# Every engine's order of steps placed anew in a decoder layer of three stages

## The diff under test

All five lists are written anew. Each holds the same steps as before: 792 for PE, 415 for ACT, 646 for DVE, 154 for POOL, 88 for the queue. Their order and the banks of the PE steps differ; nothing else in the file does. The start of each list, and for PE the stretch around the last `b_mrow`:

```diff
@@ -61,244 +61,245 @@
 
 ORDER = {
     "PE": """
-        0.a_proj:K/A 0.a_proj:V/B 0.a_proj:0/C 0.a_proj:1/D 0.a_turn:K/E 0.a_proj:2/F 0.a_proj:3/G 0.a_turn:0/A
-        0.a_turn:1/B 0.a_max:0:0/C 0.a_max:0:1/D 0.a_max:0:2/F 0.a_max:0:3/G 0.b_ct/E 0.a_max:1:0/A 0.a_mrow:0/C
-        0.a_max:1:1/D 0.a_max:1:2/F 0.a_max:1:3/G 1.a_proj:K/C 0.a_scores:0:0:0/B 0.a_scores:0:0:1/A
-        0.a_scores:0:1:0/D 0.a_mrow:1/F 0.a_scores:0:1:1/E 0.a_turn:2/G 0.a_pv:0:0/B 0.a_pv:0:1/C 0.a_max:2:0/F
...
-        7.b_maxc:0/F 7.b_turn:k/A 7.b_maxc:1/D 5.c_expert:2/G 5.c_expert:3/F 5.c_expert:4/E 7.b_max:0/B 7.b_max:1/A
-        7.b_max:2/D 7.b_max:3/B 5.c_expert:5/A 7.b_mrow/D 5.c_expert:6/B 5.c_expert:7/D 7.b_scores:0:0/C
-        7.b_scores:0:1/G 7.b_scores:0:2/F 6.c_x2t/E 7.b_pv:0/C 7.b_scores:1:0/G 7.b_scores:1:1/A 6.c_gate/F
...
+        0.a_proj:K/A 0.a_proj:V/B 0.a_proj:0/C 0.a_turn:K/D 0.a_proj:1/E 0.a_proj:2/F 0.a_proj:3/G 0.a_turn:0/A
+        0.a_turn:1/B 0.a_max:0:0/C 0.a_max:0:1/E 0.a_max:0:2/D 0.a_max:0:3/F 0.b_ct/G 0.a_max:1:0/A 0.a_max:1:1/C
+        0.a_max:1:2/E 0.a_max:1:3/D 0.a_mrow:0/F 1.a_proj:K/A 0.a_mrow:1/F 0.a_scores:0:0:0/C 0.a_scores:0:0:1/E
+        0.a_scores:0:1:0/D 0.a_scores:0:1:1/G 0.a_pv:0:0/F 0.a_turn:2/B 0.a_pv:0:1/C 0.b_cproj/E 0.a_max:2:0/A
...
+        5.c_expert:3/C 7.b_maxc:0/A 7.b_maxc:1/B 5.c_expert:4/G 5.c_expert:5/F 7.b_max:0/A 7.b_max:1/D 7.b_max:2/B
+        7.b_max:3/A 5.c_expert:6/D 5.c_expert:7/B 7.b_mrow/A 6.c_x2t/E 7.b_scores:0:0/C 7.b_scores:0:1/A
+        7.b_scores:0:2/G 6.c_gate/F 7.b_pv:0/E 6.c_expert:0/D 7.b_scores:1:0/B 7.b_scores:1:1/C 7.b_scores:1:2/A
...
     "ACT": """
-        0.a_xhi 0.w_high:0 0.w_high:1 0.w_high:2 0.w_high:3 0.a_val 0.a_hi:K 0.w_high:4 0.a_hi:0 0.w_high:5 0.a_hi:1
-        1.a_xhi 0.w_high:6 0.a_neg:0 0.w_high:7 0.b_chi 0.w_high:8 0.a_exp:0:0:0 0.w_high:9 0.a_neg:1 0.a_exp:0:0:1
...
+        0.a_xhi 0.w_high:0 0.w_high:1 0.w_high:2 0.a_val 0.w_high:3 0.a_hi:K 0.w_high:4 1.a_xhi 0.a_hi:0 0.a_hi:1
+        0.w_high:5 0.w_high:6 0.a_neg:0 0.w_high:7 0.w_high:8 0.b_chi 0.a_neg:1 0.a_exp:0:0:0 0.a_exp:0:0:1
+        0.a_exp:0:1:0 0.a_exp:0:1:1 0.w_high:9 0.w_gate 0.a_hi:2 0.w_high:10 0.a_othi:0 0.a_exp:1:0:0 0.w_high:11
...
     "DVE": """
-        0.w_lo:0 0.w_lo:1 0.w_lo:2 0.a_rope:K 0.w_lo:3 0.a_rope:0 0.a_rope:1 0.b_cln 0.a_rope:2 0.a_rope:3 0.a_lo:K
-        0.b_cn 0.a_lo:0 0.a_mx:0:0 0.a_mx:0:1 0.a_mx:0:2 0.a_mx:0:3 0.a_lo:1 0.a_mx:1:0 0.a_mx:1:1 0.a_mx:1:2
-        0.a_mx:1:3 1.a_rope:K 0.w_lo:8 0.w_lo:9 0.a_div:0:0 0.a_lo:2 0.a_div:0:1 0.a_mx:2:0 0.a_mx:2:1 0.a_mx:2:2
...
+        0.w_lo:0 0.w_lo:1 0.w_lo:2 0.a_rope:K 0.b_cln 0.w_lo:3 0.a_rope:0 0.a_rope:1 0.a_lo:K 0.a_rope:2 0.a_rope:3
+        0.b_cn 0.a_lo:0 0.a_mx:0:0 0.a_mx:0:1 0.a_mx:0:2 0.a_mx:0:3 0.a_mx:1:0 0.a_mx:1:1 0.a_mx:1:2 0.a_mx:1:3
+        0.a_lo:1 1.a_rope:K 0.w_lo:8 0.w_lo:9 0.a_div:0:0 0.a_div:0:1 0.a_lo:2 0.a_mx:2:0 0.a_otlo:0 0.a_mx:2:1
...
     "POOL": """
-        0.fills 0.a_xlo 0.a_rot:K 0.a_bias 0.a_rot:0 0.a_rot:1 0.b_crs 0.a_rot:2 0.w_plo:4 0.a_rot:3 0.w_plo:5 1.a_xlo
+        0.fills 0.a_xlo 0.a_bias 0.a_rot:K 0.b_crs 0.a_rot:0 0.a_rot:1 0.w_plo:4 0.a_rot:2 0.a_rot:3 1.a_xlo 0.w_plo:5
...
+        0.fills 0.a_xlo 0.a_bias 0.a_rot:K 0.b_crs 0.a_rot:0 0.a_rot:1 0.w_plo:4 0.a_rot:2 0.a_rot:3 1.a_xlo 0.w_plo:5
         0.w_plo:6 0.w_plo:7 0.b_clo 1.a_rot:K 0.w_plo:10 0.w_plo:11 0.w_plo:12 0.w_plo:13 0.b_ones 0.b_cri 1.a_rot:0
...
     "SP": """
-        0.a_ldx 0.w_load:0 0.w_load:1 0.w_load:2 0.w_load:3 0.consts 0.a_ldn 0.gains 0.b_ldc 0.w_load:4 0.w_load:5
-        1.a_ldx 0.w_load:6 0.w_load:7 0.w_load:8 1.b_ldc 0.w_load:9 0.a_row:0 2.a_ldx 0.w_load:10 0.a_row:1
...
+        0.a_ldx 0.a_ldn 0.w_load:0 0.w_load:1 0.w_load:2 0.gains 0.consts 0.w_load:3 0.b_ldc 1.a_ldx 0.w_load:4
+        0.w_load:5 0.w_load:6 0.w_load:7 0.w_load:8 1.b_ldc 2.a_ldx 0.a_row:0 0.w_load:9 0.a_row:1 0.w_load:10
+        0.w_load:11 0.w_load:12 0.w_load:13 0.a_row:2 0.a_row:3 1.a_ldn 1.a_row:0 3.a_ldx 1.a_row:1 1.a_row:2
...
```

More of the change, by code:

```diff
@@ new lines @@
+        0.a_scores:3:1:0/D 0.a_ot:2/B 0.a_scores:3:1:1/G 0.a_pv:3:0/C 0.a_wo:2 0.a_pv:3:1/A 0.b_cturn/E 1.a_proj:V/F
+        0.a_ot:3/D 1.a_proj:0/G 1.a_proj:1/B 0.a_wo:3 1.a_proj:2/C 1.a_turn:0/A 1.a_turn:1/F 1.a_proj:3/E
+        1.a_max:0:0/D 1.a_max:0:1/G 1.a_max:0:2/B 1.a_max:0:3/C 1.a_max:1:0/E 1.a_max:1:1/D 1.a_mrow:0/G 1.a_max:1:2/B
+        1.a_max:1:3/C 2.a_proj:K/E 1.a_scores:0:0:0/G 1.a_scores:0:0:1/A 1.a_scores:0:1:0/F 1.a_scores:0:1:1/D
+        1.a_pv:0:0/G 1.a_turn:2/A 1.a_pv:0:1/E 0.b_zt/F 1.a_mrow:1/D 1.a_ot:0/B 1.a_max:2:0/C 1.a_max:2:1/G
@@ new lines @@
+        1.a_max:2:2/E 1.a_max:2:3/D 1.a_scores:1:0:0/A 1.a_scores:1:0:1/F 1.a_scores:1:1:0/C 1.a_scores:1:1:1/G
+        1.a_pv:1:0/B 1.a_mrow:2/A 1.a_turn:3/E 1.a_wo:0 2.a_turn:K/F 1.a_pv:1:1/D 1.a_max:3:0/C 1.a_max:3:1/G
+        1.a_max:3:2/A 1.a_max:3:3/B 1.a_scores:2:0:0/E 0.b_proj:q/D 0.b_proj:k/C 0.b_proj:v/E 1.a_ot:1/G
+        1.a_scores:2:0:1/F 1.a_scores:2:1:0/A 1.a_scores:2:1:1/E 1.a_mrow:3/B 0.b_turn:q/D 1.a_pv:2:0/F 0.b_turn:k/G
+        1.a_pv:2:1/A 0.b_maxc:0/E 0.b_maxc:1/C 1.a_wo:1 1.a_scores:3:0:0/F 1.a_ot:2/B 1.a_scores:3:0:1/D
@@ new lines @@
+        1.a_scores:3:1:0/E 1.a_scores:3:1:1/A 0.b_max:0/F 1.a_pv:3:0/G 1.a_pv:3:1/D 0.b_max:1/C 2.a_proj:V/E
+        2.a_proj:0/A 0.b_max:2/B 0.b_max:3/F 2.a_proj:1/G 2.a_proj:2/D 2.a_turn:0/C 2.a_proj:3/E 0.b_mrow/A 1.a_wo:2
+        2.a_max:0:0/B 1.a_ot:3/F 2.a_max:0:1/G 2.a_max:0:2/D 2.a_max:0:3/E 2.a_turn:1/A 3.a_proj:K/C 0.b_scores:0:0/B
+        0.b_scores:0:1/F 0.b_scores:0:2/G 2.a_max:1:0/D 1.a_wo:3 2.a_mrow:0/C 0.b_pv:0/B 2.a_max:1:1/F
+        2.a_scores:0:0:0/E 2.a_scores:0:0:1/G 0.b_scores:1:0/D 2.a_max:1:2/C 2.a_scores:0:1:0/A 2.a_pv:0:0/B
@@ new lines @@
+        2.a_scores:0:1:1/E 0.b_scores:1:1/F 0.b_scores:1:2/G 2.a_turn:2/D 2.a_max:1:3/C 2.a_pv:0:1/A 2.a_mrow:1/B
+        0.b_pv:1/E 2.a_max:2:0/F 1.b_ct/G 2.a_max:2:1/C 2.a_scores:1:0:0/A 0.b_ot/B 2.a_scores:1:0:1/D
+        2.a_scores:1:1:0/E 2.a_max:2:2/F 2.a_max:2:3/G 2.a_scores:1:1:1/C 2.a_ot:0/A 2.a_turn:3/D 3.a_turn:K/E
+        2.a_mrow:2/F 2.a_pv:1:0/G 2.a_wo:0 0.b_wo/C 2.a_max:3:0/B 1.b_zt/A 2.a_max:3:1/G 2.a_max:3:2/D 2.a_max:3:3/F
+        1.b_cproj/C 2.a_pv:1:1/E 1.b_proj:q/A 2.a_ot:1/B 2.a_mrow:3/G 2.a_scores:2:0:0/D 1.b_proj:k/F
@@ new lines @@
+        2.a_scores:2:0:1/E 2.a_wo:1 0.c_x2t/G 1.b_cturn/D 2.a_pv:2:0/B 1.b_turn:q/C 0.c_gate/E 2.a_scores:2:1:0/A
+        2.a_scores:2:1:1/G 0.c_expert:0/B 0.c_expert:1/D 1.b_maxc:0/A 1.b_maxc:1/G 1.b_proj:v/E 2.a_pv:2:1/C
+        0.c_expert:2/A 0.c_expert:3/E 1.b_turn:k/B 2.a_scores:3:0:0/F 2.a_scores:3:0:1/D 2.a_scores:3:1:0/C
+        2.a_scores:3:1:1/A 0.c_expert:4/G 0.c_expert:5/E 0.c_expert:6/F 1.b_max:0/D 0.c_expert:7/C 2.a_ot:2/B
+        1.b_max:1/A 1.b_max:2/G 1.b_max:3/E 2.a_pv:3:0/F 2.a_pv:3:1/D 1.b_mrow/C 3.a_proj:V/A 3.a_proj:0/G
@@ new lines @@
+        3.a_proj:1/E 3.a_proj:2/F 3.a_proj:3/C 3.a_turn:0/B 3.a_turn:1/D 2.a_wo:2 1.b_scores:0:0/A 1.b_scores:0:1/G
+        1.b_scores:0:2/E 3.a_max:0:0/F 3.a_max:0:1/C 3.a_max:0:2/B 3.a_max:0:3/F 3.a_max:1:0/C 4.a_proj:K/A
+        3.a_mrow:0/B 3.a_max:1:1/G 3.a_max:1:2/E 3.a_max:1:3/F 1.b_pv:0/C 3.a_scores:0:0:0/B 3.a_scores:0:0:1/D
+        3.a_mrow:1/G 3.a_scores:0:1:0/E 3.a_scores:0:1:1/F 1.b_scores:1:0/A 3.a_turn:2/B 1.b_scores:1:1/C
+        1.b_scores:1:2/D 2.a_ot:3/G 3.a_pv:0:0/E 3.a_pv:0:1/F 3.a_max:2:0/A 3.a_scores:1:0:0/C 3.a_scores:1:0:1/D
@@ new lines @@
+        3.a_scores:1:1:0/B 3.a_scores:1:1:1/E 3.a_max:2:1/G 3.a_turn:3/A 3.a_max:2:2/C 3.a_max:2:3/F 4.a_turn:K/D
+        1.b_pv:1/B 3.a_max:3:0/E 3.a_mrow:2/G 3.a_max:3:1/C 3.a_max:3:2/F 2.a_wo:3 3.a_max:3:3/A 3.a_ot:0/E 2.b_ct/G
+        3.a_pv:1:0/C 3.a_mrow:3/F 3.a_pv:1:1/D 1.b_ot/A 3.a_wo:0 3.a_scores:2:0:0/G 3.a_ot:1/E 3.a_scores:2:0:1/F
+        3.a_scores:2:1:0/B 3.a_scores:2:1:1/C 3.a_pv:2:0/D 3.a_pv:2:1/A 3.a_wo:1 3.a_scores:3:0:0/G 3.a_ot:2/F
+        3.a_scores:3:0:1/E 3.a_scores:3:1:0/B 3.a_scores:3:1:1/C 3.a_pv:3:0/D 3.a_pv:3:1/A 3.a_wo:2 4.a_proj:V/G
@@ new lines @@
+        3.a_ot:3/E 4.a_proj:0/F 4.a_proj:1/B 3.a_wo:3 4.a_proj:2/C 4.a_turn:0/D 4.a_proj:3/A 4.a_turn:1/G 2.b_cproj/E
+        4.a_max:0:0/F 4.a_max:0:1/B 4.a_max:0:2/C 4.a_max:0:3/A 1.b_wo/D 4.a_max:1:0/F 4.a_max:1:1/B 4.a_max:1:2/G
+        4.a_max:1:3/C 4.a_mrow:0/A 2.b_zt/F 5.a_proj:K/A 4.a_mrow:1/B 4.a_scores:0:0:0/G 4.a_scores:0:0:1/C
+        4.a_scores:0:1:0/F 4.a_scores:0:1:1/B 4.a_pv:0:0/D 4.a_turn:2/G 4.a_pv:0:1/C 2.b_proj:q/A 4.a_ot:0/F
+        4.a_scores:1:0:0/E 4.a_max:2:0/B 4.a_max:2:1/D 4.a_scores:1:0:1/C 4.a_scores:1:1:0/G 4.a_scores:1:1:1/E
@@ new lines @@
+        4.a_wo:0 4.a_pv:1:0/F 4.a_turn:3/C 4.a_max:2:2/B 4.a_pv:1:1/G 4.a_max:2:3/E 2.b_proj:k/D 4.a_ot:1/F
+        4.a_max:3:0/B 4.a_mrow:2/G 4.a_max:3:1/E 4.a_max:3:2/C 4.a_max:3:3/G 2.b_proj:v/B 4.a_wo:1 4.a_scores:2:0:0/F
+        4.a_mrow:3/E 4.a_scores:2:0:1/C 4.a_scores:2:1:0/B 4.a_scores:2:1:1/G 1.c_x2t/F 4.a_pv:2:0/E 4.a_pv:2:1/C
```

(88 more changed lines are left out.)

296 lines of the change are left out of this document (82 added, 214 removed).

## The program it belongs to

```python
def _L0_attn_ref(x, Wq, Wkv, Wo, bo):
    ...
    q = q * cos + _rotate_half(q) * sin
    k = k * cos + _rotate_half(k) * sin
    ...
    dots = jnp.einsum('bhid,bhjd->bhij', q, k) * SCALE
    attn = jax.nn.softmax(dots, axis=-1)
    out = jnp.einsum('bhij,bhjd->bhid', attn, v)
    return out.transpose(0, 2, 1, 3).reshape(b, n, HEADS * DIM_HEAD) @ Wo + bo
...
x = _layernorm(x + _L0_attn_ref(x, L0_attn_Wq, L0_attn_Wkv, L0_attn_Wo, L0_attn_bo), axis=-1)
x = _layernorm(x + _L0_xattn_ref(ctx_768, x, mask_BxS2_bk0, ...), axis=-1)
x = _layernorm(x + _L0_ffn_ref(x, L0_ffn_gate_w, L0_ffn_expert_w), axis=-1)
```

## The kernel as it stood

| what | value |
|---|---|
| time, median of 3 runs | 675.39 us (670.3 to 677.38) |
| the profiled execution's own time | 679.43 us |
| span of the profile | 677.6 us |
| PE busy | 643.7 us (95%) |
| DVE busy | 529.6 us (78%) |
| ACT busy | 345.5 us (51%) |
| POOL busy | 183.8 us (27%) |
| mean granted TensorE clock | 0.968 |
| chain that ended last | PE 77%, DVE 10%, issue 5%, ACT 5% |

### One profiled run, no edit

How to read it: one execution, slowest core, us unless ns; L and a number is a source line. 1 busy time by engine, 2 the same in 40 slices (tenths; PEclk the granted TensorE clock), 3 DMA queues, 4 the chain that set the end, 5 groups by cost and what they waited for, 6 DMA issues and landing times.

```text
span 677.6 us, 13381 instructions
## 1 busy us (share of the span) xinstructions
PE 643.7 (95%) x4984; PEld 609.4 (90%) x4984; DVE 529.6 (78%) x1295; ACT 345.5 (51%) x661; POOL 183.8 (27%) x176
## 2 busy tenths in 40 slices
...
DMA packets 16511, 14.52 MB, mean 21 GB/s; under 512 B 4952, under 2 KB 14464, under 8 KB 16448
## 3 DMA queue, kind: packets, MB, share of 16 engines
...
## 4 chain that ended last, share of the span: by engine, by line
PE 77%; DVE 10%; issue 5%; ACT 5%; SPq 2%; DMA 1%; POOL 0%; DVEq 0%; POOLq 0%; ACTq 0%
PE bank_F L673 4%; PE bank_A L673 2%; PE bank_B L673 2%; PE bank_Y L696 2%; PE bank_G L673 2%; PE bank_E L673 2%; PE bank_Y L698 2%; PE bank_Y L697 2%; DVE mx L1209 2%; PE bank_A L804 2%; PE bank_G L804 2%; PE bank_D L673 2%; PE bank_D L597 2%; PE bank_D L596 2%; PE bank_D L595 2%
## 5 line engine op out<-in xcount | busy, mean ns | idle before, releaser
L1071 POOL TENSOR_TENSOR rot<-rot_c,rot_s 128x512 f32<-128x512 f32 x40 | 52.4, 1312 | 119.0 <-DVE rot_s L1192 108.8
L696 PE MATMUL bank_Y<-w_hi,att_hi 128*128 128x256 f32 x128 | 37.2, 291 | 0.2
L697 PE MATMUL bank_Y<-w_lo,att_hi 128*128 128x256 f32 x128 | 35.9, 280 | 0.0
L698 PE MATMUL bank_Y<-w_hi,att_lo 128*128 128x256 f32 x128 | 35.9, 280 | 0.0
L1115 POOL TENSOR_TENSOR ri<-ss,half_neg 128x8 f32<-128x8 f32 x16 | 26.1, 1650 | 32.7 <-DVE ss L1274 32.7
L673 PE MATMUL bank_F<-val,prob 128*128 128x65 f32 x240 | 30.5, 283 | 0.0
L673 PEld LDWEIGHTS bank_F<-val,prob 128*128 128x128 f32 x240 | 29.8, 201 | 0.7 <-ACT prob L924 0.3
L1090 POOL TENSOR_TENSOR rs_y<-ve_y,half_neg 128x2 f32<-128x2 f32 x8 | 5.7, 714 | 86.0 <-DVE ve_y L1165 86.0
L595 PE MATMUL bank_A<-w_hi,x_hi 128*128 128x256 f32 x60 | 18.6, 311 | 8.5 <-POOL x_lo L1060 7.5
L696 PEld LDWEIGHTS bank_Y<-w_hi,att_hi 128*128 128x128 f32 x128 | 24.3, 190 | 0.9 <-issue 0.6
L924 ACT ACTIVATE prob<-bank_B 128x512 f32<-128x512 f32 x21 | 12.5, 595 | 24.5 <-PE bank_B L661 24.4
...
## 6 DMA issues: line engine op xcount, KB each, us to landing
...
t<-mrow SPq DMA_DIRECT2D x64, 2.0 KB
...
```

The source lines that it names most:

```text
L696: mm(o, l_hi, r_hi, start=(g == 0 and it == 0 and p == 0), stop=False, skip_group_check=True)
L697: mm(o, l_hi, r_lo, start=False, stop=False, skip_group_check=True)
L698: ins_ = mm(o, l_lo, r_hi, start=False, stop=(g == HKV - 1 and p == 1), skip_group_check=True)
L1071: tt(rot[n % 2][:], rot_c[n % 2][:].rearrange("p t h d -> p (t h) d"), rot_s[n % 2][:].rearrange("p t h d -> p (t h) d"), ALU.add).then_in ...
```

## Expected

The prediction took TensorE to bound the kernel, busy 643.75 of 678.0 us. From 675.4 us it added 3.0 (start) and 2.0 (end), took off 3.0 (idle time) and 1.5 (clock): 675.9 us, range 667 to 688 us.

## On the chip

New time over old: 1.006, so slower.

| | before | after |
|---|---|---|
| time, median | 673.49 us (670.10 to 678.83, 20 runs) | 677.44 us (675.68 to 681.69, 20 runs) |
| ratio after / before, 95% interval | | 1.006 (1.0034 to 1.0086) |
| the profiled execution's own time | 679.43 us | 678.63 us |
| span of the profile | 677.6 us | 676.9 us |
| PE busy | 643.7 us | 641.8 us |

The new order is 0.6% slower, about 4 us. The two profiled executions do not show that: with 679.43 us the one of before lies just above the twenty times of its kernel (678.83 us at most). So the traces are used here for places and pauses, and the times of all executions for prices. Of the kernel before, 2 of the 52 executions recorded with the experiments (681.76 and 681.22 us) were slow ones, left out of ratios and mean clocks but not of medians.

What follows compares the result with a forecast made beforehand.

Steps and rivals of the forecast that it cites:

- TensorE bounds the kernel: Whole kernel: TensorE is busy 643.75 of 678.0 us, so all its idle time together is 34 us.
- At the end a pause of 2 us: Last scores: only four transposes of 0.5 us fill the wait for the last row of maxima, +2.0 us.
- At the start K: Opening: constants leave the queue behind the gains, K's rotation starts near 14.1 us, 3.6 us late, counted as +3.0 us.
- The queue's part: Opening: 7.2 us of gain loads go ahead of the constants, so sin leaves the queue at about 12.3 us.
- The new order wins 3.0 us of idle time elsewhere: Behind the first 40 us: the new order wins 3.0 us of TensorE's idle time, by judgement.
- And 1.5 us of clock: TensorE's granted clock: the new order wins 1.5 us of lost clock, by judgement.
- The sum: Whole kernel: 675.4 + 3.0 + 2.0 - 3.0 - 1.5 = 675.9 us.
- The most likely case: Whole kernel: time within 1% of before, given a chance of 0.52.
- The other side: First batch and 32 scores places: clock falls again, short fillers add 0.3 us each, 688 us; slower by over 1%: 0.30.

## Looking back

### Why the prediction came close, and where it was off

**The main cause.** The kernel became 0.6% slower (673.49 to 677.44 us) because in the new order TensorE has only four transposes, 0.6 us together, to run between the last transpose of row maxima and the scores that need that row back through a copy and two small DMAs. It stands 2.32 us, and its granted clock over a whole execution is lower, 0.973 in the mean of 20 executions against 0.979 in 50 of the kernel before, an estimated 4.0 us. With one expert put back between the two, nothing else of the new order undone but one VectorE step, the kernel took 673.75 us, 1.001 of before (0.9989 to 1.0032), at a clock of 0.978; with such a pause of 2.77 us made in the old order it took 677.68 us, 1.0053 of before (1.0015 to 1.0090). The rest of the new order cancels out: with that place mended it can't be told from before.

**Point by point.**

- *TensorE bounds the kernel, and only its idle time and clock can be won or lost.* Held. Idle time was 33.9 us before and 35.1 us after, and 33.9 us again in a second profile of before.
- *At the end a pause of 2 us.* The mechanism and its length were right (2.32 us; forecast +2.0). The price was too small: undoing 1.5 us of it gave back 3.7 us. The step that failed is that the pause was entered at its own length. The clock was the larger part: over all executions the mended kernel lost an estimated 14.9 us to it, the unmended one 18.3 us. In the profile of after the granted clock behind the pause was 0.60 from 630 to 640 us, so TensorE ran a good part of those 10 us at 1.2 and not at 2.4 GHz. One profile is no proof of that, as the profile of before has 0.69 there without the pause; the means over the executions are. The Trainium skill, "TensorE: Matmul & The Clock Gate", "What's actually happening", has the clock gate at either half rate or full; the trace agrees as far as it goes: the window from 24 to 25 us of before has 0.50, most others 1.00, and longer windows lie between as means of the two.
- *At the start K, the keys of the first batch element, is rotated at 14.1 us, 3.6 us late, for +3.0 us.* The queue's part held: it happened at 13.73 us, 3.2 us late, and TensorE stood 1.68 us before K's transpose and another 1.89 us for the split of a weight. That second pause was not foreseen: the split had come to stand behind a step of VectorE's that waits for the mask. The term was too large, as other waits behind it shrank, above all one for ScalarE's copies, from 3.78 to 1.79 us: the idle time grew by 1.3 us in the first 40 us and 2.1 us in the first 100 us. Its price in the time stays open: with the whole old opening put into the new order the kernel took 675.68 us, 1.8 us less, but without less idle time and with an interval that overlaps.
- *The new order wins 3.0 us of idle time elsewhere.* Held in size: from 100 to 600 us the idle time fell from 7.5 to 4.8 us, and everything behind the first 40 us but the 2.32 us pause gave 2.4 us. It was a judgement and not a reading.
- *And 1.5 us of clock.* Failed, and in sign: over all executions the new order lost an estimated 4.0 us more to the clock than the old one. The two profiles have it the other way (clocks of 0.968 before and 0.971 after), but two profiles of the same kernel before differ by 8.1 us of span (677.6 and 669.5 us) at idle times of 33.9 us each and mean clocks of 0.968 and 0.980. One trace doesn't tell what an order loses to the clock.
- *The sum.* It forecast +0.5 us, and +4.0 us came. That its 675.9 us lies so near 677.44 us is largely luck: it started from 675.39 us, the median of three runs, where twenty gave 673.49 us, and so hid more than half of the miss. Of its two parts the idle time was near (+2.0 us forecast, +1.3 us in the two profiles), the clock was not (-1.5 us forecast, an estimated +4.0 us). These two measured parts add up to more than 4 us, as each carries its own scatter. The most likely case, within 1%, was what came.
- *The other side.* 688 us, through a clock that falls again in the first batch element and short fillers at all 32 scores steps, did not happen. Over the first 40 us the granted clock was 0.87 in both profiles; TensorE's waits at the other scores were 1.1 us at the longest, and only at the last one did the new order leave next to nothing to fill it.
